# The last sequence's output projection in the bank of k, and unread products in the last two steps

## The edit

The output projection of result 31 moves from the start of step 33 to the end of step 32, writes `p_key` instead of `p_v`, and stands ahead of the turn of result 30; the addition to x moves likewise on VectorE. In every step the output projection and the last product of the feed-forward part do the matmuls that read high parts first, and those that read the low activations last, each with a wait of its own. A function `idle` issues matmuls of 512 columns into `p_s[0]`, whose values nobody reads: 5 at the end of step 32, and 16, 5, 4 and 5 at four places of step 33. The preload of ScalarE's exp tables and one wait fall away in the last step or steps.

```diff
--- before.py
+++ after.py
@@ -702,6 +702,10 @@
 
     def there(b):
         return not isinstance(b, int) or 0 <= b < STEPS
+
+    def out_bank(b):
+
+        return p_key if isinstance(b, int) and b == STEPS - 1 else p_v
 
     def run(eng, step):
 
@@ -1021,7 +1025,7 @@
             round_gated(s - 2, 1)
             copy_k(s, 0)
             gelu(s - 2, layer, 2)
-            if there(s - 2):
+            if there(s - 1) and there(s - 2):
                 act.preload_act_table_set(EXP_TABLES)
             exp(s - 1, 3, 0)
             exp(s - 1, 3, 1)
@@ -1096,8 +1100,10 @@
             layer = layer_of(b, layer)
             after_step(dve, wo_done, b)
             after_step(dve, h2_turned, b - 1)
-            nc.vector.tensor_tensor(h2[0:WIN, 0:SEQ], p_v[0:WIN, :], xT[0:WIN, columns(b, layer)], ALU.add)
-            nc.vector.tensor_tensor(h2[WIN:P, 1:SEQ + 1], p_v[WIN:P, :], xT[WIN:P, columns(b, layer, 1)], ALU.add).then_inc(h2_ready, 1)
+            if out_bank(b) is p_key:
+                after_step(dve, ffn_done, b - 1)
+            nc.vector.tensor_tensor(h2[0:WIN, 0:SEQ], out_bank(b)[0:WIN, :], xT[0:WIN, columns(b, layer)], ALU.add)
+            nc.vector.tensor_tensor(h2[WIN:P, 1:SEQ + 1], out_bank(b)[WIN:P, :], xT[WIN:P, columns(b, layer, 1)], ALU.add).then_inc(h2_ready, 1)
 
         def statistics(b):
             if not there(b):
@@ -1158,7 +1164,8 @@
             nc.vector.tensor_tensor(acc[:, :], p_q[:, :], acc[:, :], ALU.add).then_inc(result_ready, 1)
 
         def step(s, layer):
-            add_to_x(s - 2, layer)
+            if out_bank(s - 2) is p_v:
+                add_to_x(s - 2, layer)
             sum_squares(s - 1, 3)
             copy_q(s - 1, 2)
             statistics(s - 2)
@@ -1203,6 +1210,8 @@
             clip(s, 2)
             copy_q(s, 1)
             weighed_mean(s, 0, 0)
+            if out_bank(s - 1) is p_key:
+                add_to_x(s - 1, layer)
             add_result(s - 2, layer)
             rotate(s, 3, layer, 1)
             maxima(s, 1, 1)
@@ -1326,18 +1335,22 @@
             after_tile(pe, o_ready[1], b, r)
             turn(p_t, lambda c: o_tok[:, c, :, :].rearrange("p g d -> p (g d)"), o_turned)
 
-        def project_out(b, layer, pairs):
+        def project_out(b, layer):
+
             if not there(b):
                 return
             layer = layer_of(b, layer)
-            if 0 in pairs:
-                after_tile(pe, o_lo_ready, b, TILES - 1)
-            for c in pairs:
-                nc.tensor.matmul(p_v[:, :], w["wo_lo"][:, layer, c, :], oT_hi[:, c, :], start=(c == 0), stop=False)
-                nc.tensor.matmul(p_v[:, :], w["wo_hi"][:, layer, c, :], oT_lo[:, c, :], start=False, stop=False)
-                last = nc.tensor.matmul(p_v[:, :], w["wo_hi"][:, layer, c, :], oT_hi[:, c, :], start=False, stop=(c == PAIRS - 1))
-            if PAIRS - 1 in pairs:
-                last.then_inc(wo_done, 1)
+            dst = out_bank(b)
+            if dst is p_key:
+                after_tile(pe, rot_done[1], b, TILES - 1)
+            after_tile(pe, o_hi_ready, b, TILES - 1)
+            for c in range(PAIRS):
+                nc.tensor.matmul(dst[:, :], w["wo_lo"][:, layer, c, :], oT_hi[:, c, :], start=(c == 0), stop=False)
+                nc.tensor.matmul(dst[:, :], w["wo_hi"][:, layer, c, :], oT_hi[:, c, :], start=False, stop=False)
+            after_tile(pe, o_lo_ready, b, TILES - 1)
+            for c in range(PAIRS):
+                last = nc.tensor.matmul(dst[:, :], w["wo_hi"][:, layer, c, :], oT_lo[:, c, :], start=False, stop=(c == PAIRS - 1))
+            last.then_inc(wo_done, 1)
 
         def turn_h2(b):
             if not there(b):
@@ -1369,11 +1382,23 @@
             layer = layer_of(b, layer)
             for j in range(HB):
                 r = slice(0, HROWS[j])
+                after_step(pe, gated_hi_ready[j], b)
+                nc.tensor.matmul(p_v[:, :], w["w2_lo"][r, layer, j, :], gated_hi[j][r], start=(j == 0), stop=False)
+                nc.tensor.matmul(p_v[:, :], w["w2_hi"][r, layer, j, :], gated_hi[j][r], start=False, stop=False)
+            for j in range(HB):
+                r = slice(0, HROWS[j])
                 after_step(pe, gated_lo_ready[j], b)
-                nc.tensor.matmul(p_v[:, :], w["w2_hi"][r, layer, j, :], gated_lo[j][r], start=(j == 0), stop=False)
-                nc.tensor.matmul(p_v[:, :], w["w2_lo"][r, layer, j, :], gated_hi[j][r], start=False, stop=False)
-                last = nc.tensor.matmul(p_v[:, :], w["w2_hi"][r, layer, j, :], gated_hi[j][r], start=False, stop=(j == HB - 1))
+                last = nc.tensor.matmul(p_v[:, :], w["w2_hi"][r, layer, j, :], gated_lo[j][r], start=False, stop=(j == HB - 1))
             last.then_inc(w2_done, 1)
+
+        def idle(s, of, count):
+
+            if not (isinstance(s, int) and s in of):
+                return
+            after_tile(pe, p_ready[0], STEPS - 1, TILES - 1)
+            for _ in range(count):
+                nc.tensor.matmul(p_s[0][:, :, :].rearrange("p j c -> p (j c)"), w["wqkv_hi"][:, 1, 0:P], w["wqkv_hi"][:, 1, 0:512],
+                                 start=True, stop=True)
 
         def turn_x2(b, layer):
             if not there(b) or layer_of(b, layer) == 0:
@@ -1385,15 +1410,15 @@
             scores(s - 1, 1)
             after_tile(pe, kT_ready, s - 1, 1)
             weigh(s - 1, 0, 1)
-            if layer_of(s - 3, layer) == 1:
+            if layer_of(s - 3, layer) == 1 and there(s - 1):
                 after_second(pe, result_ready, s - 3)
             after_tile(pe, rot_done[0], s - 1, 2)
             project_q(s - 1, 3, layer)
             after_step(pe, ffn_done, s - 3)
             if isinstance(s, int):
                 after_tile(pe, v_copied, s - 1, 3)
-            project_out(s - 2, layer, (0,))
-            project_out(s - 2, layer, (1, 2, 3))
+            if out_bank(s - 2) is p_v:
+                project_out(s - 2, layer)
             after_tile(pe, qT_ready, s - 1, 1)
             turn_o(s - 1, 0)
             after_tile(pe, o_ready[1], s - 1, 0)
@@ -1403,6 +1428,7 @@
             after_tile(pe, oT_ready, s - 1, 0)
             turn_q(s - 1, 2)
             turn_h2(s - 2)
+            idle(s, (STEPS + 1,), 16)
             after_tile(pe, rot_done[0], s - 1, 3)
             if layer_of(s - 3, layer) == 1:
                 after_second(pe, result_ready, s - 3)
@@ -1454,6 +1480,7 @@
             if isinstance(s, int):
                 after_tile(pe, rot_done[0], s - 1, 1)
             turn_hn(s - 2)
+            idle(s, (STEPS + 1,), 5)
             after_tile(pe, rot_done[1], s, 0)
             project_k(s, 1, layer)
             turn_scores(s - 1, 2, 1)
@@ -1545,6 +1572,7 @@
             if isinstance(s, int):
                 after_step(pe, gated_ready[1], s - 2)
             hidden(s - 2, layer, 2, 0)
+            idle(s, (STEPS + 1,), 4)
             turn_scores(s - 1, 3, 0)
             after_step(pe, gelu_ready[2], s - 2)
             if isinstance(s, int):
@@ -1595,6 +1623,9 @@
                 after_tile(pe, rot_done[0], s, 1)
             if isinstance(s, int):
                 after_step(pe, hn_lo_ready, s - 2)
+            if out_bank(s - 1) is p_key:
+                project_out(s - 1, layer)
+            idle(s, (STEPS, STEPS + 1), 5)
             turn_x2(s - 2, layer)
 
         run(pe, step)
```

## What the kernel has to compute

```python
def _layer(x, wqkv, qs, ksc, wo, lg, lb, w1, b1, w2, b2):
    h = shift_token(x)                       # half of the channels one token later
    q, k, v = jnp.split(h @ wqkv, 3, axis=-1)        # 8 heads of 64
    q, k = rotary_xpos(l2norm(q) * qs, l2norm(k) * ksc)
    o = local_attention(q, k, v)             # windows of 64, each sees itself and the one before
    x = x + o @ wo
    h = shift_token(x)
    h = (h - mean(h)) / sqrt(var(h) + 1e-5) * lg + lb
    a, g = jnp.split(h @ w1 + b1, 2, axis=-1)        # 341 hidden values each
    return x + (a * gelu(g)) @ w2 + b2
...
x = x + first_branch(xn) + two_layers(xn)
```

## Baseline

| What | Value |
|---|---|
| Time, median of three runs | 1393.23 us (1390.54 to 1393.65) |
| The profiled execution: time, span | 1394.42 us, 1392.5 us |
| Busy share: PE, VectorE (DVE), GpSimd (POOL), ScalarE (ACT) | 93%, 91%, 77%, 66% |
| Granted TensorE clock, 1340 to 1355 us | 1.00 |
| Granted TensorE clock, 1370 to 1375 us | 0.50 |
| From one 512-column matmul's start to the next, chain of waits, at 1354 us and at 1362 us | 0.23 to 0.24 us and 0.43 us |
| PE busy from 850 to 1320 us, waits of PE that the profile lists there | one kind, 4.3 us in total, 12 times |
| Turned h2 read by ScalarE, last result: start; and turned hn ready to be turned | 1365.68 us; 1371.21 us |
| Turn of hn, last result | 1.09 us from 1371.35 us |
| Last vector sum of the result, and its store | 1389.06 us, 0.69 us; issued 1389.78 us |

### One profiled run, no edit

The page is one execution under the profiler, slowest core; times in us unless marked ns, Lnnn a source line. Parts: engine busy times, 40 slices in busy tenths (PEclk is TensorE's granted clock), DMA queues, the critical chain, the costliest instruction groups (busy, mean ns, idle before and its releaser), DMA issues.

```text
span 1392.5 us, 41537 instructions
## 1 busy us (share of the span) xinstructions
PE 1295.2 (93%) x14362; PEld 1060.1 (76%) x14362; DVE 1261.1 (91%) x2438; ACT 923.3 (66%) x1851; POOL 1076.3 (77%) x1235
## 2 busy tenths in 40 slices
PE   3776899999999999999999999999999999999974
PEld 3665778888888788788888888878888888888863
DVE  5456999999999999999999999999999999999972
ACT  3533577777676776777766766677776676767752
POOL 5545788888888888888888888888888888888851
PEclk9658999999999999999999999999999999999997
DMA  6641111101011101111011111111111111111100
GB/s 188 173 119 37 29 28 28 26 20 25 19 26 26 23 19 26 26 26 26 19 23 26 28 29 31 41 41 41 41 34 34 41 41 26 31 41 41 41 17 23
DMA packets 159703, 55.15 MB, mean 40 GB/s; under 512 B 121976, under 2 KB 156834, under 8 KB 159650
## 3 DMA queue, kind: packets, MB, share of 16 engines
q1 hardware_dynamic: 158738, 54.29, 16.5%
q10 hardware_dynamic: 912, 0.17, 0.1%
HBM read 12.49 MB, written 8.39 MB: 15 GB/s over the span
## 4 chain that ended last, share of the span: by engine, by line
PE 73%; DVE 10%; issue 6%; ACT 2%; POOL 1%; DVEq 1%; POOLq 0%; ACTq 0%
PE p_s L1302 7%; PE p_s L1292 6%; PE p_o L1313 4%; PE p_t L1319 4%; PE p_t L1254 4%; PE p_k L1313 4%; DVE rot L1041 3%; PE p_k L1263 3%; PE p_s L1284 2%; PE p_key L1232 2%; PE p_q L1319 2%; PE p_q L1232 2%; PE p_v L1233 2%; PE p_v L1232 2%; PE p_key L1234 2%
## 5 line engine op out<-in xcount | busy, mean ns | idle before, releaser
L790 POOL TENSOR_TENSOR qk_n<-rot 128x1024 f32<-128x1024 f32 x128 | 306.2, 2392 | 9.2 <-DVE rot L1041 8.6
L799 POOL TENSOR_TENSOR qk_n<-qk_n,rn 128x1024 f32<-128x1024 f32 x128 | 244.0, 1907 | 10.0
L807 POOL TENSOR_TENSOR oT_lo<-oT,oT_hi 128x512 fp32r<-128x512 f32 x128 | 164.5, 1286 | 10.4 <-ACT oT_hi L917 10.3
L1072 DVE TENSOR_REDUCE mx<-p_s 128x4 f32<-128x512 f32 x256 | 172.0, 682 | 0.5
L1079 DVE TENSOR_TENSOR below<-p_s,mx 128x512 f32<-128x512 f32 x256 | 169.5, 683 | 1.1
L902 ACT ACTIVATE probs<-p_s 128x512 f32<-128x512 f32 x256 | 146.0, 596 | 31.5 <-PE p_s L1302 25.1
L1041 DVE TENSOR_TENSOR rot<-p_q,turns 128x1024 f32<-128x1024 f32 x128 | 154.9, 1210 | 5.3 <-ACT sq L878 4.5
L1041 DVE TENSOR_TENSOR rot<-p_key,turns 128x1024 f32<-128x1024 f32 x128 | 155.6, 1215 | 1.4 <-POOL qk_n L790 1.3
L1051 DVE TENSOR_REDUCE ss<-sq 128x16 f32<-128x1024 f32 x128 | 155.1, 1212 | 1.0
L1302 PE MATMUL p_s<-ident,below 128*128 128x128 f32 x1024 | 149.0, 273 | 5.1 <-DVE below L1079 4.2
L910 ACT COPY oT<-p_t 128x512 f32<-128x512 f32 x128 | 74.5, 582 | 103.2 <-PE p_t L1319 103.2
(11 more groups left out here) (187 smaller groups left out, 3834.2 us busy)
## 6 DMA issues: line engine op xcount, KB each, us to landing
v_mix<-v_own SPq DMA_DIRECT2D x224, 128.0 KB, 2.7
u<-in_u SPq DMA_DIRECT2D x16, 256.0 KB, 4.7
xT<-xnT SPq DMA_DIRECT2D x16, 256.0 KB, 4.2
first_sums<-u SPq DMA_DIRECT2D x16, 256.0 KB, 4.3
acc<-first_sums SPq DMA_DIRECT2D x16, 256.0 KB, 3.1
out<-acc SPq DMA_DIRECT2D x16, 256.0 KB, 2.7
wqkv_raw<-in_wqkv SPq DMA_DIRECT2D x2, 768.0 KB, 8.9
w_raw<-in_w SPq DMA_DIRECT2D x2, 341.0 KB
```

Source lines behind the costliest of these rows:

```text
L790: nc.gpsimd.tensor_tensor(qk_n[:, r % 2].rearrange("p a (h d) -> p a h d", h=2), rot[:, 0].rearrange("p a (h d) -> p a h d", h=2), rot_swa ...
L799: nc.gpsimd.tensor_tensor(qk_n[:, r % 2], qk_n[:, r % 2], rn[:, r % 2].unsqueeze(2).to_broadcast([P, 2 * HEADS, DH]), ALU.mult).then_inc(q ...
L807: nc.gpsimd.tensor_tensor(oT_lo[:, :, at], oT[:, r % 2], oT_hi[:, :, at].bitcast(F32), ALU.subtract).then_inc(o_lo_ready, 1)
L1072: nc.vector.tensor_reduce(mx[:, g, :], p_s[g][:, :, :], AX.X, ALU.max).then_inc(max_done[g], 1)
```

## A guess before measuring

The prediction took the last 35 us, a serial chain with PE mostly idle, as where the change acts. Gains of 4.7, 3.6 and 0.5 us sum to 8.8, less 0.8 taken off: 1385.2 us, range 1381.0 to 1389.8 us.

## Measured

Faster: a run takes 0.55% less time than it did.

| | before | after |
|---|---|---|
| Time, median of 9 runs each | 1393.23 us (1390.06 to 1398.36) | 1386.18 us (1380.78 to 1391.60) |
| Ratio, 95% interval | | 0.9945 (0.9923 to 0.9967) |
| Span of the profiled execution | 1392.5 us | 1378.8 us |

The kernel is faster by about 7 us, and the interval leaves out 1. The two profiled spans differ by 13.7 us, so they can't be compared whole. I cut both at two events: the first rotary sum of GpSimd, and VectorE's start of the addition `x<-p_v` for result 30, which the change leaves where it was. What follows the second event is called the tail. It holds the chain of the last result, 31, to the end of the program, and its length is that of one execution, not a median.

What follows compares the result with a forecast made beforehand.

Steps and rivals of the forecast that it cites:

- The projection: Output projection in the last serial chain: its addition ends near 1360.0 us instead of 1364.88, a gain of about 4.7 us.
- The 0.2 us taken off for the turn of result 30: Result 30's turn and five unread products fill PE, so the turn of h2 ends 0.2 us later than it could.
- The 16 products fit under the layernorm: 16 unread products need 3.7 us at full clock, fitting the 5.5 us in which statistics and layernorm run.
- The clock at 1.00 in the hidden part: Turn of hn gains 0.4 us; first hidden product to last low part takes 8.4 us, not 11.6; gain 3.6 us.
- The products' share: Unread products keep the clock at 1.00 in the hidden part: 3.6 us gain, including 0.4 us for the dropped table load.
- One matmul instead of three behind the last low part: After the last low part, one matmul is left instead of three, a gain of 0.5 us.
- 0.8 us taken off for the added waits and a partial loss of the clock: Deduction of 0.8 us from the 8.8 us sum, for added waits in all steps and a clock partly dropping.
- The rival, added waits of 0.4 us a step: Added waits break PE's issue in looped steps, 13 us over 32 steps: 1397.5 us; slower by over 0.2% given 0.04.
- TensorE mostly idle in the tail: The last 35 us are a serial chain for the last result, with PE mostly idle.

## Looking back

### Why the prediction was right, and where it missed

The forecast was 1385.2 us, and 1386.18 us was measured. The main cause is in the chain of the last result, 31: its tail, from VectorE's start of the x addition of result 30 to the end, fell from 36.74 to 28.63 us. With every unread product taken out again the tail was 30.23 us, so by these traces 6.5 of the 8.1 us come from the earlier output projection, the order of the matmuls and the dropped wait and table load, and 1.6 us from the products. The largest piece is the output projection, whose addition to x ends 4.80 us sooner. This split is that of one execution each. By the medians the kernel without the products gained 3.45 us (the interval of its ratio stands for 1.1 to 5.9) and the whole change 7.05, which leaves 3.6 us for the products, with an uncertainty of about 4 us. In what follows a turn is a transpose on TensorE (PE), h2 is x with the output projection added, hn is h2 normalised, a low part is the rest that GpSimd computes after rounding to fp32r, and the hidden products are the matmuls that make the 341 hidden values, in three pairs of a gate product, which goes to the gelu, and one that is multiplied with it.

- **The projection, forecast 4.7 us: right.** Its addition ended 4.32 us into the tail instead of 9.12, a gain of 4.80 us. The 0.2 us taken off for the turn of result 30 were not needed: the turn of h2 followed the addition by 0.15 us, as before (0.14). Other kernels show the steps. In the old kernel with the unread products added and nothing else, so at full clock, the addition ended at 7.50 us. With the dropped wait and the new order but the old place it ended at 6.46 us: the projection started 1.98 us into the tail instead of 3.05, and the low part was ready at 1.60, so this step is the wait's. In the new place with the old order it ended at 6.20 us, as TensorE was idle for 1.76 us until GpSimd's low part was there. With the new place and the new order it ended at 4.32. So the clock gave 1.6 us, the dropped wait 1.0, and the move and the order together 2.1: neither of these two gains more than 0.3 us there without the other.
- **The 16 products fit under the layernorm: right.** They ran for 3.9 us and PE was idle for 2.05 us behind them. For half clock the forecast set 6.9 us against 5.5; but 5.5 us is the room for them, and their length at full clock was put at 3.7. No trace has the 16 at half clock.
- **The clock at 1.00 in the hidden part, forecast 3.6 us: the mis-sized term, 2.8 us measured.** The way from the addition's end to the first hidden product fell from 9.21 to 8.77 us (forecast 0.4). The way from there to the last low part fell from 11.59 to 9.24 us, not to 8.4. Of these 2.35 us, 1.90 lie ahead of the third pair's first product, at full clock instead of half, and 0.45 behind it, where the table load is gone. So of the 3.2 us that the clock should have given, turn included, it gave 2.3. The third pair had nothing to gain: before, it already ran at a granted clock of 0.98 (1380 to 1382 us). The forecast's count isn't written out, so what else it missed is an estimate: if the third gate product had followed the second gelu (end 1366.64 us) by the 0.45 us that it took behind its real releaser, it would have started at 1367.09 us and the way been 8.3 us. In PE's fixed order it stands behind a wait for the second pair's gated value (ready at 1367.55 us), and started at 1368.00 us after 1.24 us of idle time.
- **The products' share, which the prediction put at 3.2 us, the clock term without the table load: too high by the traces.** Without them the clock did fall to 0.50, but the tail grew by 1.6 us only. The projection already ran at full clock in its new place, where TensorE comes straight from other work, and the clock was back some 3.5 us after the first hidden product, where it took about 6 us before. Added to the kernel before and nothing else, the same products took 4.1 us off the tail. Of the 2.5 us between the two, 1.6 are the half clock of the old projection, which the move removes too, and 0.75 the clock's sooner return in the trace without products, whose reason is open.
- **One matmul instead of three behind the last low part, forecast 0.5 us: right.** From that part's end to the x addition it took 0.60 us instead of 1.05.
- **0.8 us taken off for the added waits and a partial loss of the clock: seen in neither trace of the changed kernel.** All waits of PE that the profile lists from 400 to 1300 us are the same before and after (4.3, 2.7, 2.0 and 0.3 us), and the stretch of the full steps was 1241.71 us before and 1242.18 and 1241.66 us in two traces after. The sum of the terms as measured is 4.80 + 0.44 + 2.35 + 0.45 and 0.07 us in what follows, 8.11 us. That the forecast came near is in part luck: the clock term was 0.8 us too high, and the 0.8 us taken off for other reasons made up for it.
- **The rival, added waits of 0.4 us a step: did not happen**, by the same rows. (32 times 0.4 us less 8.8 us gives 1397.2 us, not 1397.5.)
- **TensorE mostly idle in the tail: about half.** Before, it was busy for 17.2 of the 36.7 us.

The dropped table load was sized well, and its price is not its length. Before, it held ScalarE from 1382.40 us for 1.28 us, while the gated value that the next cast needs was ready at 1383.23; the cast started at 1383.70. After, it starts 0.04 us behind the gated value. That is 0.43 us. The Trainium skill (ScalarE: Activation LUTs, What ACT_TABLE_LOAD costs) has 1283 ns for the load itself, which the trace's 1.28 us agrees with.

The two profiled executions differ by 13.7 us, 5.6 us more than the change explains. Nearly all of it lies ahead of the first rotary sum, at 114.05 us before and 107.99 us after, in code that is the same. What makes that differ is open.

### What to carry to other kernels

Products that nobody reads are worth what the clock costs behind the idle time that is left once the real work has moved: price them last, and against the kernel with the other parts of the change in it (1.6 us here, 4.1 us on the old kernel, by one trace each). In the last steps of a pipeline, look for a result whose inputs are ready while it queues behind another's turn or in a shared bank, and let the matmuls that read the late low part come last; here the new place and the new order paid 2.1 us together and hardly anything alone. A wait that the last step doesn't need can still hold it: dropping one gave 1.0 us. Where runs vary by more than the change is worth, compare traces from an event that the change leaves alone, and take more than one of each kernel: here two of the tails lie outside what the runs of their kernels say (6.5 us gained by the tail and 1.1 to 5.9 by the runs without the products, 5.0 and 0.1 to 3.9 with the old order).

### What the runs showed of the hardware

**The same fill didn't always hold the clock.** In the six traces of five kernels with the 16 products, TensorE was idle for 2.01 to 2.06 us ahead of the turn of hn. Behind that the clock fell to 0.50 with the projection not moved and with the old order, both with all products, and, behind another 1.70 us of idle time, with the 16 alone; it stayed at 1.00 in both traces of the changed kernel and in the old kernel with the products. Where it fell, the way from the first hidden product to the last low part took 10.1 to 10.3 us instead of 9.24. The Trainium skill (TensorE: Matmul & The Clock Gate, What's actually happening) says that the activity window behind the gate is free-running and is not reset by a kernel. By that rule like gaps can end differently, and these traces agree; that it is the cause here they don't show.

**The start varies by more than the change gains.** The first rotary sum came at 107.97 to 114.63 us in the eight traces. The windows of before and of after show one thing that differs there, the granted clock; before:

```profile
50.00:100.00 50.00, 37.87 (x218) 33.92 (x218) 22.42 (x70) 19.00 (x39) 21.14 (x28) 0.57 0.55 139
```

and after:

```profile
50.00:100.00 50.00, 31.38 (x214) 28.67 (x212) 21.59 (x61) 18.82 (x38) 18.87 (x26) 0.67 0.57 145
```

It isn't the whole reason: with the old order the clock from 40 to 100 us was 0.71, and the first rotary sum still came at 114.63 us.
